# Attention scores made twice, by rows for the maxima and by columns for P

### What is the reference?

```python
qkv = jnp.einsum('bsd,od->bso', x, w_project)
qkv = jnp.transpose(qkv.reshape(b, s, 3, NUM_HEAD, HEAD_DIM), (2, 0, 3, 1, 4))
q, k, v = (qkv[0], qkv[1], qkv[2])
att = jnp.einsum('bhqd,bhkd->bhqk', q, k) / math.sqrt(HEAD_DIM)
causal = jnp.triu(jnp.ones((s, s), dtype=bool), k=1)
att = jnp.where(causal[None, None, :, :], jnp.float32(-1000000000.0), att)
att = jax.nn.softmax(att, axis=-1)
out = jnp.einsum('bhqk,bhkd->bhqd', att, v)
out = jnp.transpose(out, (0, 2, 1, 3)).reshape(b, s, d)
return jnp.einsum('bsd,od->bso', out, w_out)
```

### Which lines change?

In `attend`, one round is a group of four heads and a sequence. TensorE makes the row scores of a round a round ahead, in pieces of up to 512 columns, only for VectorE to find each row's maximum. The negative maxima, as a high and a low part, are turned (8 transposes a round), copied by ScalarE and placed by DMA as two further rows of q, against two rows of ones in kT. Scores are then made by columns (keys on partitions), with the maximum already taken off by the product; on the diagonal a bfloat16 product of mask and identity adds the mask. ScalarE makes the exponentials straight from PSUM, and they are the moving operand of the product with V and of a second one with a tile of ones, which gives the sums. The output is in columns, is divided there and stored turned, so `attend_out` loads it turned and its transposes go. q and kT are loaded in three groups of 32 rows instead of four, head by head. The 31 blocks of zeros are written three at a time, each time half a round is normalised.

```diff
-        sm = s.sb("sm", [P, R, L])
-        pT = s.sb("pT", [P, NPT, NQT, P])
-        ps_s = s.ps("ps_s", [P, NS, L])
-        ps_t = s.ps("ps_t", [P, 2, 4, P])
+        shift_rows = s.sb("shift_rows", [2 * HG, B, NCH, CH])
+        p = s.sb("p", [P, 2, HG, CH])
+        ps_s = s.ps("ps_s", [P, NS, CH])
+        ps_a = s.ps("ps_a", [P, NA, CH])
+        ps_o = s.ps("ps_o", [P, NO, CH])
+        ps_l = s.ps("ps_l", [P, NO, CH])
...
-            with pool.Fori(0, N_TILES * SLOT_TILE // Z_ROWS) as i:
-                nc.gpsimd.dma_start(rows(a["s_xs"], i * Z_ROWS, Z_ROWS), zeros[:, :, :]).then_inc(z_out, 16)
+            N_Z = N_TILES * SLOT_TILE // Z_ROWS
+            PER = N_Z // (NHG * B * NCH - 1) + 1
+            with pool.Fori(0, N_Z // PER) as i:
+                s.hold(pool, norm_ok, Z + NO + i + 1)
+                for n in range(PER):
+                    nc.gpsimd.dma_start(rows(a["s_xs"], (i * PER + n) * Z_ROWS, Z_ROWS), zeros[:, :, :]).then_inc(z_out, 16)
...
-                def turn(u):
...
-                            last = nc.tensor.transpose(ps_t[:, half, k % 4, :], p[:, u % R, k * P:(k + 1) * P], ident[:, :])
...
+            def tile(c, b, j):
...
+                nc.tensor.matmul(ps_a[:, ring(j) % NA, 0:n], q[0:K_ROWS, b, h, t * P:(t + 1) * P].bitcast(F32R),
+                                 kT[0:K_ROWS, b, h, k:k + n].bitcast(F32R), start=True, stop=True).then_inc(a_full, 1)
+            def turn_rows(c, b, half):
...
+                for t in range(TT):
+                    last = nc.tensor.transpose(ps_a[0:2 * HG, r % NA, t * P:(t + 1) * P],
+                                               shift[:, half, t, :, :].rearrange("p h n -> p (h n)"), ident[:, :])
+            def score(c, b, k):
...
+                pe.wait_ge(exp_ok, Z + (c * B + b) * JOBS + k + 1)
+                on_diagonal = kb >= half * TT
+                last = nc.tensor.matmul(ps_s[:, k % NS, lo:hi], kT[:, b, h, kb * P:(kb + 1) * P].bitcast(F32R),
+                                        q[:, b, h, half * CH + lo:half * CH + hi].bitcast(F32R), start=True, stop=not on_diagonal)
+                if on_diagonal:
+                    last = nc.tensor.matmul(ps_s[:, k % NS, lo:lo + P], mask_b[:, :], ident_b[:, :], start=False, stop=True)
+            def weigh(c, b, step, sums):
...
+                for h in range(HG):
+                    r = slice(h * HD, (h + 1) * HD)
+                    dst = (ps_l if sums else ps_o)[r, half, lo:hi]
+                    last = nc.tensor.matmul(dst, ones[:, :] if sums else v_rows[:, b, kb, r], p[:, step % 2, h, lo:hi],
+                                            start=(kb == 0), stop=(kb == (half + 1) * TT - 1))
...
+            for j in range(AHEAD):
+                if j == N_LOW:
+                    turn_rows(0, 0, 0)
+                tile(0, 0, j)
+            def quad(c, b, before, after):
+                for k in range(JOBS):
+                    step, h = k // HG, k % HG
+                    if k == 0:
+                        pe.wait_ge(shift_in[b][0], Z + (c + 1) * HG * 16)
+                    if k == TT * HG:
+                        pe.wait_ge(shift_in[b][1], Z + (c + 1) * HG * 16)
+                    score(c, b, k)
+                    if k < TAIL:
+                        tile(c, b, AHEAD + k)
+                    if k == TAIL:
+                        turn_rows(c, b, 1)
+                    if after:
+                        for j in tiles_ahead(k):
+                            if j == N_LOW:
+                                turn_rows(*after, 0)
+                            tile(*after, j)
+                    last = (c, b, step - 1) if step else before and (*before, len(STEPS) - 1)
+                    if last and h % 2:
+                        weigh(*last, h == 3)
...
+                    nc.scalar.activation(p[:, step % 2, h, lo:hi], ps_s[:, k % NS, lo:hi], ACT.Exp, scale=SCALE).then_inc(exp_ok, 1)
...
+                if t >= TT and part == 0:
+                    nc.vector.tensor_reduce(dst, src, AX.X, ALU.max).then_inc(top_ok, 1)
+                else:
+                    nc.vector.tensor_tensor_reduce(junk[:, j % NA, 0:n], src, mask[:, CH - n:CH], 1.0, -HIGH,
+                                                   ALU.add, ALU.max, dst).then_inc(top_ok, 1)
...
+                nc.vector.reciprocal(rec[:, :], ps_l[:, half, :]).then_inc(rec_ok, 1)
...
+                nc.vector.tensor_tensor(oT[:, b, half * CH:(half + 1) * CH], ps_o[:, half, :], rec[:, :], ALU.mult).then_inc(norm_ok, 1)
...
 def attend_out(nc, a, w):
...
-                sp.dma_start(o[:, ch, :, :], rows(a["s_o"], tok, CH)).then_inc(o_in[ch], 16)
+                src = a["s_o"].rearrange("(r x) d -> r (x d)", x=T // D)[:, bass.ds(tok, CH)]
+                sp.dma_start(o[:, ch, :, :], src.rearrange("(k p) t -> p k t", p=P)).then_inc(o_in[ch], 16)
...
-                    for t in range(TT):
-                        last = nc.tensor.transpose(ps_t[:, k % NT, t * P:(t + 1) * P], o[:, slot, t, k * P:(k + 1) * P], ident[:, :])
-                    last.then_inc(t_full, 1)
...
-                    nc.scalar.copy(oT_hi[:, slot, k, :].bitcast(F32R), ps_t[:, k % NT, :]).then_inc(t_hi_ok, 1)
+                    nc.scalar.copy(oT_hi[:, slot, k, :].bitcast(F32R), o[:, slot, k, :]).then_inc(o_hi_ok, 1)
```

More of the change, by code:

```diff
@@ L1244, in attend @@
 def attend(nc, a, late_weights):
[L1255 to L1261, removed]
+    NS, NA, NO = 2, 2, 2
+    STEPS = [(half, k) for half in range(NCH) for k in range(TT * (half + 1))]
+    JOBS = len(STEPS) * HG
+    TILES = [(h, t, 0) for h in range(HG) for t in range(TT)]
+    TILES += [(h, t, part) for h in range(HG) for t in range(TT, NQT) for part in range(2)]
+    N_LOW = HG * TT
+    TAIL = 6
+    ROW_JOBS = (N_LOW, len(TILES) + 1)
+    K_ROWS = 3 * HD
+    K_ALL = K_ROWS + 2
     SCALE = 1.0 / float(HD) ** 0.5
@@ L1286, in attend @@
-        w_in = s.sem("w_in")
+        ident_b = s.sb("ident_b", [P, P], BF16)
+        mask = s.sb("mask", [P, CH])
+        mask_b = s.sb("mask_b", [P, P], BF16)
+        ones = s.sb("ones", [P, HD])
+        q = s.sb("q", [K_ALL, B, HG, L])
+        kT = s.sb("kT", [K_ALL, B, HG, L])
+        v_rows = s.sb("v_rows", [P, B, NQT, P])
+        junk = s.sb("junk", [P, NA, CH])
+        top0 = s.sb("top0", [P, HG, TT])
+        top1 = s.sb("top1", [P, HG, TT, 2])
+        topm = s.sb("topm", [P, HG, TT])
@@ L1287, in attend @@
+        s_full, exp_ok, a_full, top_ok, topm_ok, first_ok, shift_ok, r_full, rows_ok = (s.sem(n) for n in (
+            "s_full", "exp_ok", "a_full", "top_ok", "topm_ok", "first_ok", "shift_ok", "r_full", "rows_ok"))
+        pv_ok, rec_ok, norm_ok = (s.sem(n) for n in ("pv_ok", "rec_ok", "norm_ok"))
         z_out = s.pool_dma_sem("z_out")
-        g_in, o_out = s.sems("g_in", B), s.sems("o_out", B)
+        qk_in = [s.sems(f"qk_in{b}_", HG) for b in range(B)]
+        v_in, o_out = s.sems("v_in", B), s.sems("o_out", B)
@@ L1289, in attend, with span, over_quads @@
+        shift_in = [s.sems(f"shift_in{b}_", NCH) for b in range(B)]
         block = s.block()
[L1290 to L1297, removed]
+        def span(step):
+            half, k = STEPS[step]
+            return max(0, k * P - half * CH), CH
+        def over_quads(eng, quad):
+            quad(0, 0, None, (0, 1))
+            with eng.Fori(0, NHG - 1) as c:
+                quad(c, 1, (c, 0), (c + 1, 0))
+                quad(c + 1, 0, (c, 1), (c + 1, 1))
+            quad(NHG - 1, 1, (NHG - 1, 0), None)
@@ L1299, in _, with tiles_ahead, ring, load @@
+        AHEAD = len(TILES) - TAIL
+        width = [CH - span(k // HG)[0] for k in range(JOBS)]
+        upto = lambda k: AHEAD * sum(width[TAIL + 1:k + 1]) // sum(width[TAIL + 1:])
+        def tiles_ahead(k):
+            return range(upto(k - 1), upto(k)) if k > TAIL else range(0)
+        def ring(j):
+            return j + (j >= N_LOW)
         @block.sync
         def _(sp):
-            def load(group, b):
+            def load(c, b):
                 part = slice(b * L, (b + 1) * L)
[L1303 to L1309, removed]
@@ L1320, in _ @@
[L1320 to L1329, removed]
+                for h in range(HG):
+                    for dst, name, parts in ((q, "s_q", (0, 0, 1)), (kT, "s_k", (0, 1, 0))):
+                        for n, which in enumerate(parts):
+                            sp.dma_start(dst[n * HD:(n + 1) * HD, b, h, :],
+                                         a[name][bass.ds(c, 1), which, h * HD:(h + 1) * HD, part].rearrange("g d t -> (g d) t")).then_inc(qk_in[b][h], 16)
@@ new lines, in load_v, with place_rows @@
+            def load_v(c, b):
+                sp.dma_start(v_rows[:, b, :, :], a["s_v"][b * L:(b + 1) * L, bass.ds(c * P, P)].rearrange(
+                    "(t p) n -> p t n", p=P)).then_inc(v_in[b], 16)
+            def place_rows(c, b, half):
+                s.hold(sp, rows_ok, Z + (c * B + b) * NCH + half + 1)
+                for h in range(HG):
```

(105 more changed lines are left out.)

169 lines of the change are left out of this document (93 added, 76 removed).

### What does the profiler show before the change?

The page is one execution under the profiler, slowest core; times in us unless marked ns, Lnnn a source line. Parts: engine busy times, 40 slices in busy tenths (PEclk is TensorE's granted clock), DMA queues, the critical chain, the costliest instruction groups (busy, mean ns, idle before and its releaser), DMA issues. The chain is left out here.

```text
span 3153.3 us, 37163 instructions
## 1 busy us (share of the span) xinstructions
PE 2301.9 (73%) x11073; PEld 1429.5 (45%) x11073; DVE 1956.2 (62%) x2492; ACT 1082.4 (34%) x1724; POOL 963.3 (31%) x549
## 2 busy tenths in 40 slices
PE   7999566666666666673599495788887699259992
PEld 3444222222222222262455374555655577149991
DVE  4777599999999999866100341777876521324443
ACT  3545233333323323231111110556665121036661
POOL 1111276666666666402100202000000021233345
PEclk9999889989989989986799797889988889679996
DMA  3443577667567667265300447654542511367776
GB/s 138 155 157 145 182 227 220 203 192 231 175 193 216 190 211 225 99 218 218 121 27 10 151 177 268 238 108 91 108 127 80 197 62 41 127 220 284 279 267 247
DMA packets 252372, 537.89 MB, mean 171 GB/s; under 512 B 20564, under 2 KB 83300, under 8 KB 251588
## 3 DMA queue, kind: packets, MB, share of 16 engines
q1 hardware_dynamic: 240084, 494.68, 48.4%
q0 software_dynamic: 12144, 41.43, 3.4%
HBM read 376.46 MB, written 159.57 MB: 170 GB/s over the span
## 5 line engine op out<-in xcount | busy, mean ns | idle before, releaser
L596 POOL TENSOR_TENSOR scan_inp<-scan_du,scan_b_bc 128x1024 f32<-128x1024 f32 x256 | 601.1, 2352 | 373.8 <-DVE scan_h L611 311.9
L611 DVE TENSOR_TENSOR_SCAN scan_h<-scan_decay,scan_inp 128x1024 f32<-128x1024 f32 x256 | 582.1, 2279 | 36.4 <-POOL scan_inp L596 36.0
L673 PE MATMUL scan_ps_y<-scan_hc,scan_ident 128*128 128x512 f32 x1024 | 513.7, 626 | 76.2 <-DVE scan_y L623 76.2
L582 ACT ACTIVATE scan_decay<-scan_delta,scan_a_cur 128x1024 f32<-128x1024 f32 x256 | 286.2, 1118 | 639.8 <-DVE scan_h L611 639.7
L655 PE MATMUL scan_ps_c<-scan_cs,scan_sel 96*128 96x512 bf16 x512 | 160.5, 396 | 269.3 <-DVE scan_hc L635 236.7
L635 DVE TENSOR_TENSOR scan_hc<-scan_h,scan_ps_c 128x1024 f32<-128x1024 f32 x256 | 306.1, 1196 | 46.6 <-PE scan_ps_c L655 46.6
L673 PEld LDWEIGHTS scan_ps_y<-scan_hc,scan_ident 128*128 128x128 f32 x1024 | 203.3, 200 | 256.6 <-issue 137.3
L655 PEld LDWEIGHTS scan_ps_c<-scan_cs,scan_sel 96*128 96x128 bf16 x512 | 34.3, 100 | 478.0 <-DVE scan_hc L635 421.9
L1417 ACT ACTIVATE att_p<-att_sm,att_low 128x128 f32<-128x128 f32 (+7 forms) x256 | 199.2, 778 | 128.9 <-DVE att_low L1455 126.0
L1455 DVE CUSTOM_DVE_ANT_0 att_sm<-att_ps_s,att_mask 128x128 f32<-128x128 f32 (+7 forms) x256 | 192.3, 751 | 58.4 <-PE att_ps_s L1356 58.2
L1369 PE MATMUL att_ps_t<-att_ident,att_p 128*128 128x128 f32 x1152 | 191.3, 289 | 49.7 <-DVE att_pT L1483 35.7
(11 more groups left out here) (286 smaller groups left out, 4467.6 us busy)
## 6 DMA issues: line engine op xcount, KB each, us to landing
scan_b_bc<-s_b SPq DMA_DIRECT2D x256, 512.0 KB, 10.6
att_q<-s_q SPq DMA_DIRECT2D x32, 512.0 KB, 13.2
att_kT<-s_k SPq DMA_DIRECT2D x32, 512.0 KB, 15.1
s_xs<-att_zeros POOLq DMA_DIRECT2D x31, 512.0 KB, 27.4
moe_xs<-s_xs SPq DMA_DIRECT2D x31, 512.0 KB, 5.6
moe_wgu<-in_wg SPq DMA_DIRECT2D x31, 512.0 KB, 4.3
moe_wgu<-in_wu SPq DMA_DIRECT2D x31, 512.0 KB, 5.1
moe_wd<-in_wd SPq DMA_DIRECT2D x31, 512.0 KB, 4.3
```

What stands on the lines that cost most here:

```text
L582: nc.scalar.activation(decay[:, n % RD, :], delta[:, b, :], ACT.Exp, scale=a_cur[:, b, n:n + 1]).then_inc(exp_ok, 1)
L596: nc.gpsimd.tensor_tensor(inp[:, n % R, :], du[:, b, :], b_bc[:, k, :], ALU.mult).then_inc(inp_ok, 1)
L611: nc.vector.tensor_tensor_scan(h[:, n % NH_, :], decay[:, n % RD, :], inp[:, n % R, :], 0.0, ALU.mult, ALU.add).then_inc(scan_ok, 1)
L673: last = nc.tensor.matmul(ps_y[:, half * 512:half * 512 + 512], ident[:, :], hc[:, n % R, half * 512:half * 512 + 512], start=(n == 0), st ...
```

### How fast was the old version?

| what | value |
|---|---|
| median of 3 | 3154.43 us (3152.57 to 3164.01) |
| the profiled execution's own time | 3155.07 us |
| its span in the profile | 3153.3 us |
| TensorE / VectorE / ScalarE / GpSimd busy | 73% / 62% / 34% / 31% |
| granted TensorE clock, mean | 0.895 |
| the attention stage | from about 1942 to 2423 us of the span |
| the stage of the attention's output | from there to about 2500 us |

### What was predicted before the run?

TensorE was taken to set the pace in the attention stage. Terms of +43 - 15 - 10 - 17 - 12 gave about -11 us; +15 for clock and +10 for late rows made +14. Predicted 3166 us, range 3105 to 3215.

### Did it help?

The kernel now needs 0.81% more time.

| | before | changed |
|---|---|---|
| median, us | 3155.49 (3152.57 to 3164.01, 6 runs) | 3181.09 (3174.99 to 3189.15, 6 runs) |
| ratio to before | | 1.0081, 95% interval 1.0070 to 1.0092 |
| span of the profiled execution, us | 3153.3 | 3177.7 |
| TensorE busy in the span, us | 2301.9 | 2355.9 |
| VectorE / ScalarE busy, us | 1956.2 / 1082.4 | 1892.9 / 990.0 |

The account below looks back on a forecast made before the run.

Parts of the forecast that it names:

- TensorE's work: Attention stage: 210 us of transposes go and 253 us of products come, 43 us more, with some 15 back from wider pieces.
- lower clock: Attention stage: denser TensorE work lowers the granted clock from 0.92 to 0.89 on 460 us, +15 us.
- half the gaps gone: Attention stage: half of TensorE's roughly 60 us of gaps go, as VectorE and ScalarE lose copies; -30 us.
- late rows of maxima: Attention stage: maxima's DMA queued behind 3 MB of loads, +20 us; late shift rows in most of eight rounds, +10.
- start, its useful work taken off: Start of attention: zeros spread, but 42 row tiles first, some 30 us with about 17 of useful TensorE work; gain 15 to 20.
- output stage: Output stage: 64 transposes, 11.5 us, and their waits go, a gain of about 12 us.
- The mask products: Attention stage, TensorE: 256 added mask products cost about 20 us, estimated at half a shift transpose each.
- The products by ones: Attention stage, TensorE: sums by ones have as many columns as P times V, so they add 79 us.
- The second scores: Attention stage, TensorE: the same columns of scores made once more add 143 us.

### Why was the prediction right in direction and short in size?

The forecast was 3166 us, between 3105 and 3215, with "slower by over 0.5%" the likeliest at 0.42. Measured were 3181.1 us against 3155.5, slower by 0.81% (0.70 to 0.92%). The direction held and the forecast size was about half of the real one. (The sum behind it gives +14 us, which is 3168 and not 3166.)

**The main cause.** The change gives TensorE some 28 us more work at full clock, as forecast. What was to pay for it, shorter waits, did not come: long stops took the place of the short gaps, and the clock stood at half speed behind them, in all nearly twice as long as before. With a copy in place of VectorE's reciprocal of the sums (which leaves the inverse out), and the DMAs of the row maxima issued between the loads, but every TensorE product kept, the kernel took 3142.6 us, 0.9962 of the time before (0.9943 to 0.9981), against 1.0081 for the change: 38 us, more than the whole loss of 25.6. Alone, the copy gave 20 us and the reordering 10. The stops are not the whole cause: with 78% of the products by ones left out and the stops in place, the kernel took 3150.0 us, 0.9985 of before (0.9969 to 1.0001). Either the stops or that part of the added work is enough to make up the loss.

The main phase, from the first column score to the last output, shows where the time went. The low clock's share is an estimate: half of the time that TensorE was busy at clock 0.50, as a 512 column score took 0.80 us there and 0.40 at 1.00. What is left of the busy time is work at full clock. All in us:

| kernel | length | work at full clock | added by the low clock | idle |
|---|---|---|---|---|
| before | 443.2 | 348.7 | 26.1 | 68.4 |
| changed | 481.3 | 365.5 | 51.2 | 64.6 |
| changed, copy for reciprocal | 460.4 | 364.1 | 52.8 | 43.5 |
| changed, reciprocal in four pieces | 475.6 | 363.3 | 60.9 | 51.4 |
| changed, maxima's DMAs between the loads | 469.8 | 368.2 | 42.5 | 59.1 |
| changed, that and the copy | 443.3 | 367.1 | 38.9 | 37.3 |
| changed, 78% of products by ones out | 449.5 | 313.7 | 55.2 | 80.6 |
| changed, two thirds of row columns out | 463.5 | 326.2 | 74.7 | 62.6 |
| changed, mask products out | 464.6 | 339.3 | 53.1 | 72.3 |

So the 38 us that the main phase grew are 17 of work and 25 of low clock, less 4 of idle time. Against the forecast, with the measured terms taken from the two profiled executions (spans of 3153.3 and 3177.7 us):

| step of the forecast | forecast, us | measured, us |
|---|---|---|
| TensorE's work | +28 | +28.5 (16.8 here, 11.7 in the start) |
| lower clock | +15 | +25.1 |
| waits: half the gaps gone (-30), late rows of maxima (+20, +10) | 0 | -3.8 |
| start, its useful work taken off | -17 | -6.3 |
| output stage | -12 | -15.8 |
| rest of the span | 0 | -3.3 |
| sum | +14 | +24.4 |

The two steps that missed most are the start, by 11 us, and the clock, by 10. A third miss is hidden in the waits: TensorE's stops at VectorE's new reciprocals, 22.7 us, were put at nothing. The direction rests on the allowances for the clock and the late rows, 25 us together against a sum of -11 without them, and the clock's had the wrong reason. So it is in part luck.

**The clock, "0.92 to 0.89", +15.** It was set down to denser TensorE work. It fell from 0.93 to 0.87 in the main phase, and not under dense work but behind stops: 65.1 us at the low level (1.2 GHz) before and 126.3 after. In the trace a stop of 5.7 us, ended at 2126.6, goes with 20 us at 0.50 from 2124.7 on, with one more stop in them, and products of 0.40 us take 0.80. The Trainium skill (TensorE: Matmul & The Clock Gate, "What's actually happening") says that the array falls to 1.2 GHz when it has been idle and goes back to 2.4 GHz once it has been busy. The trace agrees: behind the start there are nine low stretches in the phase, and each begins during a stop of 1.5 to 6.0 us or at most 1.5 us behind one. Before, 53.2 us of idle time in gaps of under 1 us left the clock at 1.00 outside the start and three stretches of 17 us, each at a stop of 3.5 us. Issuing the maxima's DMAs between the loads cut the low clock's share from 51.2 to 42.5 us, and with the copy to 38.9. The copy alone did not cut it (52.8), though the mean clock rose to 0.88.

That also bears on why taking work away brought so little while the stops remained. With two thirds of the row columns left out, the work at full clock is 39 us less, and the low clock takes back 23.5 of them, at a mean of 0.81; the kernel is 35 us faster (27.5 in the profiled execution, 9 of them in the start). With 78% of the products by ones left out TensorE was busy 47.8 us less and the kernel 31 us faster; there it was idle time that took back 16.

**The waits, "half of TensorE's roughly 60 us of gaps to go".** The idle time of the main phase was 68.4 us before and 64.6 after. That this is near the forecast's net of 0 is luck, as its parts did not come as forecast. The short gaps did go, and more than half of them: from 53.2 to 15.4 us. But new stops came in their place. The forecast counted the copies that VectorE loses and left out what it gains: a reciprocal over 128x512 values in PSUM, 3.36 us each and 53.7 us in all, where the kernel before inverted 128x4 values a tile. It sits ahead of the row maxima in VectorE's order, TensorE has two buffers for row scores, and it stood still 2.8 to 3.8 us at seven of the sixteen, 22.7 us together. The Trainium skill (VectorE: DVE Perf Modes, "First, the fixed hardware budget") says that the reciprocal is an iterative divide with a repeat count of 8. The trace shows 3.36 us against 0.69 for the multiplication of the same shape, about five times as long; what the steps of the divide take, no run shows. Cut into four pieces with maxima between them, the kernel took 3176.0 us: idle time fell by 13 of the 21 us that the copy took away, so the length of the one instruction counts for more than half of it, but the low clock then added 10 us more than in the changed kernel, for a reason that stays open.

**The rows of maxima behind the loads, 20 us and then 10 more for late rows.** The mechanism was right and the two together too large: 18.3 us of TensorE's waits, in four stops of 6.0, 5.7, 5.1 and 1.5 us. What was not seen is what a stop costs beyond itself: with the DMAs issued between the loads, the idle time fell by 5.5 us only, as loads came late instead, and the low clock's share by 8.7.

**TensorE's work, "43 us more, 15 given back".** At full clock it is 16.8 us more in the main phase and 11.7 in the start, where 23.5 us were busy at a clock of 0.50, so the 28 was sound. Not all single prices were. The mask products, priced at 20 us, gave 17 of the kernel's time when left out (26 of work at full clock, of which idle time took back 8), though their group reads 59.3. The products by ones, priced at 79 less a part for their width, gave 47.8 us of busy time for 78% of them, so some 61 for all. The second scores, priced at 143, gave 43 us of work at full clock, start included, for two thirds of their columns. The prices were taken from groups whose records overlap, 432 us for a TensorE that is busy 375; most likely the sum came out right because the same error stood on the side of what the change takes away.

**The start, "gain 15 to 20".** It was 42.8 us instead of 37.4, with 23.5 us of row scores done in it at half clock, so 12 us at full: a gain of some 6. The row tiles took 36 us and not some 30, behind 6.6 us in which TensorE waited for the first loads. The burst of zeros alone is worth 12 us: with only the zeros moved, the kernel before took 3145.7 us, 0.9963 of its time (0.9950 to 0.9976). The change took that gain and spent it on the 42 row tiles.

**The output stage, "about 12".** It came out 15.8 us shorter (80.5 to 64.7 us). No run takes its turns and their waits apart.

What stays open: how the change would do with no stop at all. The run nearest to it left five waits of 1.8 to 3 us at late loads, and leaves out the inverse.

### What carries over to other kernels?

When an engine off the critical path gets new work, price its longest single instruction beside its sum, and ask how many buffers the bottleneck engine can fill meanwhile: here, with two, a reciprocal of 3.36 us stopped TensorE for 2.8 to 3.8 us at seven places. Do not read idle time as one sum: 68 us of it, mostly in short gaps, went with 65 us at the low clock, and 65 us of it, mostly in long stops, with 126. Small DMAs that the next product waits for are better not queued behind bulk loads, though the loads put behind them can then come late, and a long fill is worth writing bit by bit on its own account: that one line brought 12 us without the rest of the change.

### What did the runs show of the hardware?

- A reciprocal of 128x512 float32 from PSUM takes 3.36 us on VectorE, a multiplication of that shape 0.69.
- Four products of 128x32 into the four quarters of PSUM's partitions, with 512 float32 columns each, take 1.06 us together at the full clock and 1.56 in a pack during which the clock fell, behind a stop of 3.8 us.
- A product of 128 bfloat16 columns that shows 0.23 us in its record cost 0.07 us of the kernel's time, the mean of 256 left out.
- Stops of 1.5 to 6.0 us went with stretches of 7 to 21 us at clock 0.50, in each of nine cases in one kernel; 53 us of gaps of under 1 us each, in another, left the clock at 1.00 except at its three stops of 3.5 us.
- SyncE's queue took 12 us to issue 24 loads of 128 KB, and up to 4.1 us for four small DMAs behind them.
- Leaving TensorE work out while its stops remain lowered the granted clock, from 0.87 to 0.86 (masks), 0.84 (ones) and 0.81 (rows).
